# Weight loads of a fused two-layer transformer moved from ScalarE's queue to the sync queue

**Trace summary.** The page is one execution under the profiler, slowest core; times in us unless marked ns, Lnnn a source line. Parts: engine busy times, 40 slices in busy tenths (PEclk is TensorE's granted clock), DMA queues, the critical chain, the costliest instruction groups (busy, mean ns, idle before and its releaser), DMA issues.

```text
span 633.3 us, 16854 instructions
## 1 busy us (share of the span) xinstructions
PE 572.8 (90%) x7136; PEld 485.4 (77%) x7136; DVE 462.2 (73%) x764; ACT 434.2 (69%) x601; POOL 453.4 (72%) x387
## 2 busy tenths in 40 slices
PE   5999999978789999999999999999999979773796
PEld 5878888857678888888888888888878767673475
DVE  4686756867668878877887887877787756518796
ACT  0624311278698898898878879789888878801794
POOL 5034426539989998998998998999799777633221
PEclk9999999999999999999999999999999989957999
DMA  8160004009999999999999999999999999960001
GB/s 289 48 196 0 2 22 87 2 22 178 181 182 201 173 193 196 180 198 203 192 197 190 197 189 188 201 189 194 188 193 169 178 209 185 184 135 1 1 26 41
DMA packets 317195, 91.79 MB, mean 145 GB/s; under 512 B 305984, under 2 KB 316224, under 8 KB 317120
## 3 DMA queue, kind: packets, MB, share of 16 engines
q1 hardware_dynamic: 311680, 86.66, 79.7%
q10 hardware_dynamic: 5440, 4.06, 2.4%
HBM read 13.11 MB, written 1.05 MB: 22 GB/s over the span
## 4 chain that ended last, share of the span: by engine, by line
PE 39%; POOL 21%; DVE 15%; DMA 10%; ACT 7%; issue 4%; SPq 3%; ACTq 0%; POOLq 0%; DVEq 0%
POOL p_lo L487 15%; PE PS L1163 12%; DMA pT_lo<-p_lo 10%; PE PS L1413 7%; DVE small L1015 5%; PE PS L1296 3%; PE PS L1430 3%; POOL roped L476 3%; ACT probs L665 3%; PE PS L1273 2%; PE PS L1278 2%; PE PS L1274 2%; SPq L374 2%; POOL roped L473 2%; PE PS L1186 2%
## 5 line engine op out<-in xcount | busy, mean ns | idle before, releaser
L487 POOL TENSOR_TENSOR p_lo<-probs,p_hi 128x1280 f16<-128x1280 f32 (+7 forms) x128 | 304.0, 2397 | 40.0 <-DMA pT_lo<-p_lo 19.8
L665 ACT ACTIVATE probs<-PS,small 128x640 f32<-128x640 f32 (+7 forms) x256 | 173.5, 744 | 43.8 <-DVE small L1015 41.1
L1015 DVE TENSOR_REDUCE small<-PS 128x2 f32<-128x1280 f32 (+7 forms) x128 | 172.9, 1352 | 28.3 <-PE PS L1413 26.7
L674 ACT CAST p_hi<-probs 128x1280 f16<-128x1280 f32 (+7 forms) x128 | 145.7, 1162 | 2.2 <-DMA pT_hi<-p_hi 2.2
L1413 PE MATMUL PS<-k_hi,q_hi 64*128 64x512 f32 (+2 forms) x384 | 75.4, 387 | 10.8 <-ACT probs L665 9.1
L1430 PE MATMUL PS<-v_hi,pT_hi 128*128 128x65 f16 x1152 | 79.6, 195 | 1.4 <-DMA pT_hi<-p_hi 1.0
L1434 PE MATMUL PS<-v_lo,pT_hi 128*128 128x64 f16 x1152 | 79.4, 195 | 0.0
L1413 PE MATMUL PS<-k_lo,q_hi 64*128 64x512 f32 (+2 forms) x384 | 78.4, 402 | 0.0
L1430 PEld LDWEIGHTS PS<-v_hi,pT_hi 128*128 128x128 f16 x1152 | 74.2, 99 | 5.4 <-issue 3.1
L1434 PEld LDWEIGHTS PS<-v_lo,pT_hi 128*128 128x128 f16 x1152 | 73.2, 99 | 0.5
L1413 PE MATMUL PS<-k_hi,q_lo 64*128 64x512 f32 (+2 forms) x384 | 67.6, 346 | 0.0
(11 more groups left out here) (197 smaller groups left out, 1312.6 us busy)
## 6 DMA issues: line engine op xcount, KB each, us to landing
wgu_nat<-L_ffn_w_gate_up SPq DMA_DIRECT2D x2, 1024.0 KB, 9.3
wo_nat<-L_attn_wo ACTq DMA_DIRECT2D x8, 256.0 KB, 4.1
wkq_nat<-L_attn_wq ACTq DMA_DIRECT2D x6, 256.0 KB, 5.3
x<-L_attn_x SPq DMA_DIRECT2D x4, 256.0 KB, 3.9
wdn_nat<-L_ffn_w_down SPq DMA_DIRECT2D x1, 1024.0 KB, 11.0
wfc_nat<-L_ffn_w_fc SPq DMA_DIRECT2D x1, 1024.0 KB, 7.0
wpj_nat<-L_ffn_w_proj SPq DMA_DIRECT2D x1, 1024.0 KB, 10.6
pT_hi<-p_hi SPq DMA_TRANSPOSE x64, 5.5
```

The source lines that it names most:

```text
L487: nc.gpsimd.tensor_tensor(p16_lo[G % 2][:, cols], probs[G % 2][:, cols], p16_hi[G % 2][:, cols], ALU.subtract).then_inc(p_lo_done, 1)
L665: nc.scalar.activation(probs[G % 2][:, start:start + w], PS[:, src:src + w], ACT.Exp, bias=nmax[:, 4 * (G % 2) + u:4 * (G % 2) + u + 1]).t ...
L674: nc.scalar.copy(p16_hi[G % 2][:, cols], probs[G % 2][:, cols]).then_inc(p_hi_done, 1)
L1015: nc.vector.tensor_reduce(nmax[:, first:first + 2], both_heads(part)[:, :, 0:blocks(G, part) * P], AX.X, ALU.max, negate=True).then_inc(nm ...
```

**Old kernel.**

- time, median of 3 runs: 635.08 us (635.07 to 635.49)
- the profiled execution's own time: 635.07 us, span 633.3 us
- TensorE busy: 572.8 us (90%)
- VectorE busy: 462.2 us (73%)
- ScalarE busy: 434.2 us (69%)
- GpSimd busy: 453.4 us (72%)
- from 262 to 310 us (48.00 us): TensorE busy 46.98, VectorE 37.85, ScalarE 40.52, GpSimd 45.41 us
- GpSimd idle before the low half (`p_lo`), for the low transposes: 19.8 us, 15 times
- DMA queue of the sync engine: 311680 packets, 86.66 MB, 79.7% of the 16 engines' span
- DMA queue of ScalarE: 5440 packets, 4.06 MB, 2.4%
- chain that ended last: PE 39%, POOL 21%, DVE 15%, DMA 10%, ACT 7%, issue 4%, SPq 3%

**Computes.**

```python
    x = x + _L0_attn_ref(_layernorm(x, axis=-1), L0_attn_Wq, L0_attn_Wk, L0_attn_Wv, L0_attn_Wo)
    x = x + _L0_ffn_ref(_layernorm(x, axis=-1), L0_ffn_w_gate_up, L0_ffn_w_down)
    x = x + _L1_attn_ref(_layernorm(x, axis=-1), L1_attn_wq, L1_attn_wk, L1_attn_wv, L1_attn_wo)
    x = x + _L1_ffn_ref(_layernorm(x, axis=-1), L1_ffn_w_fc, L1_ffn_w_proj)
...
        # _L1_attn_ref
        xq = (x @ wq).reshape(Bx, Tx, N_HEAD, HEAD_DIM)
        xk = (x @ wk).reshape(Bx, Tx, N_KV_HEAD, HEAD_DIM)
        xv = (x @ wv).reshape(Bx, Tx, N_KV_HEAD, HEAD_DIM)
        cos, sin = _rope_cos_sin(Tx, HEAD_DIM, x.dtype)
        xq = xq * cos + _rotate_half(xq) * sin
        xk = xk * cos + _rotate_half(xk) * sin
        xk = jnp.repeat(xk, n_rep, axis=2)
        xv = jnp.repeat(xv, n_rep, axis=2)
        scale = 1.0 / np.sqrt(HEAD_DIM)
        scores = jnp.einsum('bqhd,bkhd->bhqk', xq, xk) * scale
        causal = jnp.tril(jnp.ones((Tx, Tx), dtype=bool))
        scores = jnp.where(causal[None, None], scores, -jnp.inf)
        probs = jax.nn.softmax(scores, axis=-1)
        out = jnp.einsum('bhqk,bkhd->bqhd', probs, xv).reshape(Bx, Tx, N_HEAD * HEAD_DIM)
        return out @ wo
```

**Modification.** The two load functions and their calls leave ScalarE's program. The sync engine issues the same transfers at the same steps, ahead of the step's two transposes. Sizes, buffers, semaphores and waits stay the same.

```diff
@@ sync engine
+            def load_wo(g):
+                sp.dma_start(wo_nat[:], wo_b[2 * g * P:2 * (g + 1) * P, :].rearrange("(c p) n -> p c n", p=P))\
+                  .then_inc(wo_landed, 16)
...
             for G in range(STEPS):
+                g, n, p, r = of_step(G)
+                if n == 0 and g + 2 < NG:
+                    sp.wait_ge(wkq_split, g + 2)
+                    load_wkq(g + 2)
+                if n == 4:
+                    if g:
+                        sp.wait_ge(wo_split, g)
+                    load_wo(g)
                 if G >= 3:
                     sp.wait_ge(pv_done, G - 2)
                 transpose_hi(G)
@@ ScalarE
-            def load_wkq(g):
-                act.wait_ge(wkq_split, g)
-                act.dma_start(wkq_nat[:, :, 0:HEAD], rows(wk_b)[:, :, g * HEAD:(g + 1) * HEAD]).then_inc(wkq_landed, 16)
-                act.dma_start(wkq_nat[:, :, HEAD:KQ],
-                              rows(wq_b)[:, :, 4 * g * HEAD:4 * (g + 1) * HEAD]).then_inc(wkq_landed, 16)
-
-            def load_wo(g):
-                if g:
-                    act.wait_ge(wo_split, g)
-                act.dma_start(wo_nat[:], wo_b[2 * g * P:2 * (g + 1) * P, :].rearrange("(c p) n -> p c n", p=P))\
-                   .then_inc(wo_landed, 16)
...
                 if n == 5 and g + 2 < NG:
                     split_wkq_high(g + 2)
-                if n == 0 and g + 2 < NG:
-                    load_wkq(g + 2)
-                if n == 4:
-                    load_wo(g)
```

**Forecast.** In the attention no engine has much room, and the sync queue's almost gapless transposes are as close. About a quarter of 9.7 us of moved issues is paid: 635.1 + 2.4 = 637.5 us, range 634.4 to 642.5.

**Effect.** Slower: a run takes 0.89% more time than it did.

With the loads on the sync queue the kernel takes 641.36 us (median of 4 runs, 640.26 to 642.29) against 635.29 us before on the same chip. The ratio is 1.0089, 95% interval 1.0072 to 1.0106: about 6 us slower. (The medians differ by 6.1 us; by the ratio the loss is 5.7 us.) The profiled executions took 635.07 us before and 642.07 us after. Their spans are 633.3 and 640.3 us; of the 7.0 us between them 6.0 lie between the start of the first transpose and the end of the last row.

A forecast was written before the change was run, and what follows sets the result against it.

The forecast's parts named there:

- the share paid: Sync queue's transposes in the attention: about a quarter of the added issue time lengthens the kernel, 2.4 us.
- the issue time: Load issues moved ahead of sync-queue transposes: 6 x 1.12 + 8 x 0.375 = 9.7 us, an upper bound of the loss.
- the queue's waits for the low half: Sync queue waiting for the probabilities' low half: 68.7 us in 33 waits, most of its slack, about 1.5 us a pair.
- ScalarE gains next to nothing: ScalarE's queue in the attention: it issues loads while the engine computes, so removing them gains next to nothing.

**Why the prediction was right, and too small in size.**

The prediction was 637.5 us, 634.4 to 642.5, slower by over 0.2% with a chance of 0.63. The time is 641.36 us, in the upper part of a wide range. Direction and mechanism hold: issues that ScalarE's queue made beside its engine's work delay the transposes of the sync queue. The loss was put at 2.4 us and is 6.1 by the medians, 5.7 by the ratio, more than twice as much.

**The main cause.** The sync queue issues the attention's transposes almost without a break, and the weight loads that were moved to it take its time. That is shown: with the loads left on ScalarE's queue and only semaphore increments of the same length (1.18 us at step 0 and 0.72 us at step 4 of a group) in the sync queue, the kernel took 641.88 us against 636.39 us beside it, and with twice as many 648.11 us. Transfers of 384 bytes in the same places gave 641.87 us against 635.59. A loss of this size needs no load's data in this queue and no DMA instruction; time of the queue is enough.

**Where the time comes out.** The moved issues add 11.9 us of gaps ahead of transposes. The gaps that the queue had ahead of its low transposes shrink by 5.8 us, from 15.6 to 9.8, and the rest lengthens the stretch of the transposes by 5.9 us. GpSimd may write the low half of a step only when the low transpose of two steps before has landed; it idles 26.8 us for low transposes instead of 19.8, and TensorE, which reads them, 10.7 instead of 4.0.

**The step that failed: the share paid.** The prediction took a quarter of the issue time as paid, 2.4 of 9.7 us. It reasoned that 64 pairs of transposes need 324 us, at their shortest rows, of 420, and that the queue's waits for the low half, 68.7 us, were slack. Neither was slack. The 128 transposes' rows on the sync queue sum to 398.1 us; with all weight loads after the first left out they still sum to 385.7, a mean of 3.01 us against shortest rows of 2.4 to 2.7. The queue had 15.6 us of visible gaps ahead of its low transposes. The 68.7 us of waits run for the most part beside the row before them: with the loads put between the two transposes of a step, where 79.9 us of wait seemed to stand, the kernel still took 640.6 us. Measured, the change pays 0.48 of the gap that it adds (5.7 of 11.9 us). With the tiny transfers it is 0.57, with the increments 0.41 once and 0.52 doubled, and 0.34 with the key and query weights alone on the sync queue. Why only a part is paid is argued and not shown: the prediction put it down to stretches in which the chain goes through TensorE and VectorE. The share isn't even, at least: of the 4.2 us of gaps added up to step 16 the transposes carry 2.7 on, of the 7.7 us added after it 3.2.

**The term that was too small: the issue time.** 9.7 us were taken from the rows on ScalarE's queue, 0.389, 0.728 and 0.375 us. On the sync queue they became 0.58, 0.47 and 0.58 us in their median, with 0.05 to 0.1 us between rows; the gaps grew by 11.9 us at 13 places (10.7 us by the usual gaps of 1.24 us for a pair and 0.73 us for a single load, the rest in longer ones). The first pair, counted in the sum, is off the path. The larger part of the miss is the share: 9.7 us at the measured 0.48 are 4.7 us, and 11.9 us at a quarter are 3.0.

**ScalarE gains next to nothing: right in effect, incomplete in its reason.** The prediction said that ScalarE's queue issues while the engine computes. The timeline before bears it out: the exponential

```profile
295.98 0.68 ACT L665 ACTIVATE probs<-PS,small 128x512 f32<-128x512 f32 x1
```

and the cast from 296.55 us on run beside the issue from 296.04 to 296.87. ScalarE's busy time is 434.8 us after and 434.2 before. With the loads back on ScalarE's queue, the tiny transfers and the increments in the sync queue cost as much as the change within the intervals, so nothing was seen to be gained by taking them off. But the loads weren't free there: with all later ones left out the kernel took 632.2 us, 3.4 us less, and the transposes' rows shrank by 12.4 us in sum. Of these, 10.5 us stand at the steps beside which ScalarE's queue issues the loads. After the change the rows sum to 398.3 us, and 10.5 us of excess stand right behind the loads on the sync queue instead: the loads go on stretching transposes, with their issue time on top. The Trainium skill, in Trainium Kernel Development and Optimization, section Key Constraints, says that DMAs of the sync, ScalarE and GpSimd queues share the same 16 engines and that issuing from several of them "only saves the sequencer's issue time". On the issue time these runs agree: that saving is what was given up, 5.7 us by the ratio.

**What stays open.** Why a load on ScalarE's queue stretches transposes of the sync queue was not isolated. Nor are the rows a fixed cost: with the doubled increments, and the loads where they were before, they sum to 393.2 us. What share of the queue's added time is paid was measured and not derived. The Trainium skill, in Perfetto Trace Analysis, section DMA Instruction — HWDGE (DVE, Sync), describes a descriptor generator that sequencers share and lock in turn, with the wait for it inside the profiled row; the 12.4 us of shorter rows would fit that as well as shared DMA engines.

**What to carry to other kernels.**

A queue whose rows fill 95% of a stretch (398.1 of 420.5 us here) has little to give, even when its rows are "only" issues and its waits look long: add up the gaps between rows before counting on slack. A transfer that isn't urgent belongs on a queue that isn't feeding the pipeline, however small it is: here the issue of 384 bytes cost as much as that of 256 KB. It isn't free there either, since the loads on ScalarE's queue cost 3.4 us. To tell the time of a queue from the data that it moves, put tiny transfers, or semaphore increments, in the places of the transfers.

**What the runs showed of the hardware.**

- The issue of a copy on the busy sync queue took 0.577 us in the median for 384 bytes and 0.582 us for the 256 KB of the output weights; on ScalarE's queue the latter took 0.375 us.
- A semaphore increment on the sync queue costs about 0.06 us: 18 of them lengthened a gap from 0.10 to 1.18 us, 10 of them to 0.72 us.
- Loads on one queue lengthen the transposes' rows on another: 398.1 us for 128 rows with 20 loads on ScalarE's queue, 385.7 us without the 19 later ones. The excess follows the loads from the steps beside them to the steps behind them when they move to the transposes' own queue, 10.5 us in both cases.
